# Sums of the probabilities ahead of the values, and scores placed by the kind of block

**Profile.** How to read it: one execution, slowest core, us unless ns; L and a number is a source line. 1 busy time by engine, 2 the same in 40 slices (tenths; PEclk the granted TensorE clock), 3 DMA queues, 4 the chain that set the end, 5 groups by cost and what they waited for, 6 DMA issues and landing times.

```text
span 3302.7 us, 38201 instructions; the slowest of 8 cores (3296.8 to 3302.7 us)
## 1 busy us (share of the span) xinstructions
PE 3205.2 (97%) x12172; PEld 1357.2 (41%) x12172; DVE 1791.7 (54%) x3140; ACT 1010.5 (31%) x1329; POOL 154.6 (5%) x269
## 2 busy tenths in 40 slices
PE   7899999999989999999999999999999999999999
PEld 3343333333333333344444444444444444444444
DVE  5676777767776774155366666556666300435000
ACT  2344644665556775422111111111111000111000
POOL 0010100010000000000010001000000000000000
PEclk9999999999999999999999999999999999999999
DMA  5322032101321001114343234541222322223332
GB/s 166 101 73 71 27 105 94 58 26 52 109 77 58 25 32 53 61 60 145 108 147 130 78 120 143 186 137 60 77 79 91 119 97 78 78 69 112 127 115 88
DMA packets 84642, 299.75 MB, mean 91 GB/s; under 512 B 10080, under 2 KB 10464, under 8 KB 79712
## 3 DMA queue, kind: packets, MB, share of 16 engines
q1 hardware_dynamic: 58336, 215.53, 19.5%
q10 hardware_dynamic: 17152, 50.34, 5.0%
q0 software_dynamic: 8960, 31.46, 2.7%
HBM read 241.71 MB, written 55.57 MB: 90 GB/s over the span
## 4 chain that ended last, share of the span: by engine, by line
PE 91%; ACT 3%; issue 2%; DVE 2%; DMA 1%; ACTq 0%; DVEq 0%; SPq 0%
PE ps L882 37%; PE ps L896 18%; PE ps L742 15%; PE ps L785 7%; PE ps L762 6%; PE ps L806 3%; PE ps L713 2%; ACT mem L974 2%; PE ps L766 1%; PE ps L729 1%; ACT mem L1023 0%; DMA mem<-wu 0%; ACT mem L936 0%; DMA wgq<-mem 0%; DMA mem<-wq 0%
## 5 line engine op out<-in xcount | busy, mean ns | idle before, releaser
L882 PE MATMUL ps<-mem 128*128 128x512 f32 x2816 | 1209.5, 592 | 0.0
L882 PEld LDWEIGHTS ps<-mem 128*128 128x128 f32 x2816 | 535.0, 190 | 673.9 <-issue 673.9
L896 PE MATMUL ps<-mem 128*128 128x512 f32 x1408 | 604.8, 592 | 0.0
L742 PE MATMUL ps<-mem 128*128 128x512 f32 x1152 | 518.9, 603 | 12.5 <-DVE mem L1312 10.9
L1013 ACT ACTIVATE mem<-mem 128x1024 bf16<-128x1024 f32 (+2 forms) x156 | 139.7, 896 | 1004.7 <-DVE mem L1185 1004.7
L896 PEld LDWEIGHTS ps<-mem 128*128 128x128 f32 x1408 | 267.5, 190 | 336.7 <-issue 336.7
L742 PEld LDWEIGHTS ps<-mem 128*128 128x128 f32 x1152 | 214.1, 191 | 299.8 <-issue 298.5
L974 ACT ACTIVATE mem<-ps 128x1024 bf16<-128x1024 f32 (+2 forms) x320 | 287.6, 899 | 100.7 <-PE ps L713 89.5
L1453 DVE TENSOR_TENSOR mem<-mem,ps 128x512 f32<-128x512 f32 x88 | 60.6, 688 | 472.0 <-PE ps L882 440.7
L762 PE MATMUL ps<-mem 64*128 64x512 f32 (+3 forms) x1280 | 297.6, 542 | 7.1 <-ACT mem L952 1.8
L1023 ACT ACTIVATE mem<-ps 128x1024 f32<-128x1024 f32 (+1 forms) x320 | 278.3, 902 | 45.8 <-PE ps L766 40.0
(11 more groups left out here) (97 smaller groups left out, 1877.1 us busy)
## 6 DMA issues: line engine op xcount, KB each, us to landing
mem<-wgq SPq DMA_DIRECT2D x88, 512.0 KB, 3.7
mem<-wuq SPq DMA_DIRECT2D x88, 512.0 KB, 4.6
mem<-wdq SPq DMA_DIRECT2D x32, 1408.0 KB, 7.6
mem<-wq ACTq DMA_DIRECT2D x32, 512.0 KB, 3.6
mem<-wo ACTq DMA_DIRECT2D x32, 512.0 KB, 3.8
mem<-wg SPq DMA_DIRECT2D x18, 512.0 KB, 3.7
mem<-wu SPq DMA_DIRECT2D x18, 512.0 KB, 3.7
wgq<-mem SPq DMA_DIRECT2D x18, 512.0 KB, 2.8
```

The costliest lines, as they stand in the source:

```text
L742: ins = pe.matmul(bank, w[:, i, :], src[:, i, :], start=(i == 0), stop=(i == 7))
L882: ins = pe.matmul(S_p[gi % 2][:, w, :], GW[gi % 2][:, w, i, :], XB[c % 2][:, i, :], start=(i == 0), stop=(i == 7))
L896: ins = pe.matmul(o_bank(di), DW[di % 2][:, i, :], hq[G_IX[c] % 2][:, i, :], start=(i == 0), stop=(i == NHC - 1))
```

**Old kernel.**

- time, median of 3 runs: 3385.61 us (3304.62 to 3432.65)
- the profiled execution's own time: 3304.57 us
- its span, slowest core: 3302.7 us (3296.8 to 3302.7 over the cores)
- granted TensorE clock, by core: 0.994 to 0.996
- PE busy: 3205.2 us, 97%
- DVE busy: 1791.7 us, 54%
- ACT busy: 1010.5 us, 31%
- POOL busy: 154.6 us, 5%
- chain of waits, share of PE: 91%
- PE busy, attention stage from 160 to 1360 us, per 100 us: 90.55 to 98.95 us

**Task.**

```python
xn = _layernorm(x)
q, k, v = xn @ Wq + bq, xn @ Wk + bk, xn @ Wv + bv     # 16 query heads, 4 key heads of 64
attn = softmax(where(causal, q @ k.T / 8, NEG_INF))
s = _layernorm_affine(attn @ v) @ Wo + bo
g = silu(fp4_linear(silu(fp4_linear(xn, w_gate)) * fp4_linear(xn, w_up), w_down))
return x + s * g
```

**Change tried.** In each block the sums of the probabilities are issued ahead of the products with the values, and take over the wait for the exponentials or the mask; ScalarE copies the denominators first. `score_places` now names a slot for each score of a block: `a` ahead of the first logits, `m` between the two logits, `e` behind them, `v` between sums and values, `f` and `g` inside the projection. The number of scores of a block stays; with two scores and a K, Q or O projection they go from `a`, `e` to `a`, `f`; with three and no projection from `a`, `m`, `e` to `a`, `e`, `v`; with four and such a projection from `a`, `m`, `e`, `f` to `a`, `e`, `f`, `g`. ScalarE does at most one piece of quantising ahead of its copies of the numerators and denominators and the rest behind, and VectorE spreads its pieces over all scores of the block. The functions that estimate the engines' times for `place_pieces` count the same scores as before; those lines are left out.

```diff
@@ -115,9 +115,13 @@
 def score_places(blk):
 
     sc = scores_of(blk)
-    inside = sc[-1:] if len(sc) > 2 and blk in FILL else []
-    front = sc[:len(sc) - len(inside)]
-    return front, inside
+    if blk in FILL and FILL[blk][0] != "V":
+        slots = {0: "", 2: "af", 3: "aef", 4: "aefg"}[len(sc)]
+    elif blk in FILL:
+        slots = {0: "", 2: "ae", 3: "aef", 4: "amef"}[len(sc)]
+    else:
+        slots = {0: "", 2: "ae", 3: "aev", 4: "amev"}[len(sc)]
+    return dict(zip(slots, sc))
 
 
 def sc_tile(c, s):
@@ -278,13 +282,13 @@
 
 XUSE = [("N", 0), ("N", 1)] + [("S", p, s) for p in range(2) for s in range(4)] + [("M", 0)]
 for _blk, (_pair, _b) in enumerate(BLOCKS):
-    _front, _inside = score_places(_blk)
-    XUSE += [("S", q, s) for q, s in _front]
+    _at = score_places(_blk)
+    XUSE += [("S", *_at[k]) for k in "amev" if k in _at]
     if _b == 0 and _pair + 1 < PAIRS:
         XUSE.append(("M", _pair + 1))
     if _blk in LN_STEP and LN_STEP[_blk][1] == 4:
         XUSE.append(("N", LN_STEP[_blk][0]))
-    XUSE += [("S", q, s) for q, s in _inside]
+    XUSE += [("S", *_at[k]) for k in "fg" if k in _at]
 XUSE.append(("N", LN_NO["A", 3]))
 X_NO = {u: i for i, u in enumerate(XUSE)}
 SC = [u[1:] for u in XUSE if u[0] == "S"]
@@ -721,7 +725,7 @@
             pe.wait_ge(rm_v, SC_NO[pair, n_steps(pair // NP) - 1] + 1)
             pe.transpose(X_p[:, 0, 0:128], mx[pair % 2], ident).then_inc(x_pe, 1)
 
-        def project(g, bank, inside):
+        def project(g, bank, at):
             kind, c, o = g
             if kind == "V":
                 pe.wait_ge(wv_in, 16)
@@ -730,9 +734,8 @@
                                     start=(i == 0), stop=(i == 7))
                     if i == 7:
                         ins.then_inc(pj_pe, 1)
-                    if i == 3:
-                        for pair, s in inside:
-                            score(pair, s)
+                    if i == 3 and "f" in at:
+                        score(*at["f"])
                 return
             w = w_tile(g)
             src = QA[c % 2] if kind == "O" else XB[c % 2]
@@ -742,9 +745,10 @@
                 ins = pe.matmul(bank, w[:, i, :], src[:, i, :], start=(i == 0), stop=(i == 7))
                 if i == 7:
                     ins.then_inc(pj_pe, 1)
-                if i == 3:
-                    for pair, s in inside:
-                        score(pair, s)
+                if i == (2 if "g" in at else 3) and "f" in at:
+                    score(*at["f"])
+                if i == 5 and "g" in at:
+                    score(*at["g"])
 
         def logits(g):
             B, e = divmod(g, 2)
@@ -776,10 +780,6 @@
             for e in range(2):
                 g = 2 * B + e
                 kt, off = k_tile(c, 2 * b + e)
-                if b < 2:
-                    pe.wait_ge(mk_g, 4 * pair + 2 * b + e + 1)
-                else:
-                    pe.wait_ge(e_a, g + 1)
                 for j in range(4):
                     f = (p % 2) * 128 + 32 * j
                     ins = pe.matmul(V_p[32 * j:32 * j + 32, off:512], v_t[:, kt, f:f + 32],
@@ -801,6 +801,10 @@
             for e in range(2):
                 g = 2 * B + e
                 off = k_tile(c, 2 * b + e)[1]
+                if b < 2:
+                    pe.wait_ge(mk_g, 4 * pair + 2 * b + e + 1)
+                else:
+                    pe.wait_ge(e_a, g + 1)
                 for h in range(2):
                     j = 2 * h + e
                     ins = pe.matmul(D_p[32 * j:32 * j + 32, off:512], ones[:, 0:32], probs[g % 4][:, h, off:512],
@@ -815,7 +819,7 @@
                 ln_stats(1)
             if n >= 4:
                 evicted(FIRST[n - 4])
-            project(g, pj_bank(g), [])
+            project(g, pj_bank(g), {})
             if n >= 8:
                 for _ in range(spread(8, 6, n - 8)):
                     score(*early.pop(0))
@@ -828,23 +832,27 @@
         logits(1)
         for B in range(NBLK):
             pair, b = BLOCKS[B]
-            front, inside = score_places(B)
-            if front:
-                score(*front[0])
+            at = score_places(B)
+            if "a" in at:
+                score(*at["a"])
             if B + 1 < NBLK:
                 logits(2 * B + 2)
-            for x in front[1:-1]:
-                score(*x)
+            if "m" in at:
+                score(*at["m"])
             if B + 1 < NBLK:
                 logits(2 * B + 3)
-            if len(front) > 1:
-                score(*front[-1])
+            if "e" in at:
+                score(*at["e"])
             if b == 0:
                 pe.wait_ge(vv_g, PJ_V["V", pair // NP, 3])
+            sums(B)
+            if "v" in at:
+                score(*at["v"])
+            elif b == 0 and pair + 1 < PAIRS:
+                max_rows(pair + 1)
             values(B)
-            if b == 0 and pair + 1 < PAIRS:
+            if "v" in at and b == 0 and pair + 1 < PAIRS:
                 max_rows(pair + 1)
-            sums(B)
             if B in LN_STEP and LN_STEP[B][1] == 4:
                 ln_stats(LN_STEP[B][0])
             if B in FILL:
@@ -854,7 +862,7 @@
                 elif g[0] != "O":
                     pe.wait_ge(nm_v, 4 * (LN_NO["X", g[1]] + 1))
                 pe.wait_ge(e_a, min(2 * B + 4, 2 * NBLK))
-                project(g, pj_bank(g), inside)
+                project(g, pj_bank(g), at)
 
         gi = di = 0
         for kind, c in FFN:
@@ -869,7 +877,7 @@
                         for o in range(8):
                             if o >= 2:
                                 pe.wait_ge(pj_a, PJ_NO["O", 3, o - 2] + 1)
-                            project(("O", 3, o), o_bank(o), [])
+                            project(("O", 3, o), o_bank(o), {})
                     pe.wait_ge(g_in[gi % 2], 32 * (gi // 2 + 1))
                     if gi >= 2:
                         pk, pc, ph = G_SEQ[gi - 2]
@@ -1019,15 +1027,15 @@
             off = k_tile(pair // NP, 2 * b + e)[1]
             ac.wait_ge(s_pe, g + 1)
             if B >= 2:
-                ac.wait_ge(av_pe, B - 1)
+                ac.wait_ge(va_pe, B - 1)
             ac.activation(probs[g % 4][:, :, off:512], S_p[e][:, :, off:512], AF.Exp).then_inc(e_a, 1)
 
         tk = [0, 0, 0]
 
-        def follow(n):
+        def follow(n, most=99):
 
             tk[0] += n
-            while True:
+            for _ in range(most):
                 if tk[2] < NA and 6 * tk[2] - 5 <= min(tk[0], 6 * tk[1] + 2):
                     absolutes(tk[2])
                     tk[2] += 1
@@ -1067,30 +1075,31 @@
         follow(sum(EARLY_PIECES) - tk[0])
         for B in range(NBLK):
             pair, b = BLOCKS[B]
-            front, inside = score_places(B)
-            if front:
-                score_copy(*front[0])
+            at = score_places(B)
+            if "a" in at:
+                score_copy(*at["a"])
             if B + 1 < NBLK:
                 exp(2 * B + 2)
             if B - 1 in FILL and FILL[B - 1][0] == "O":
                 store_s(FILL[B - 1])
-            for x in front[1:-1]:
-                score_copy(*x)
+            if "m" in at:
+                score_copy(*at["m"])
             if B + 1 < NBLK:
                 exp(2 * B + 3)
-            if len(front) > 1:
-                score_copy(*front[-1])
-            if B > 0:
-                follow(PIECES[B - 1])
+            if "e" in at:
+                score_copy(*at["e"])
+            follow(PIECES[B - 1] if B > 0 else 0, 1)
+            if "v" in at:
+                score_copy(*at["v"])
             if b == 0 and pair + 1 < PAIRS:
                 max_copy(pair + 1)
             if b == n_blocks(pair // NP) - 1:
-                ac.wait_ge(va_pe, B + 1)
+                ac.wait_ge(av_pe, B + 1)
                 if pair > 0:
                     ac.wait_ge(at_v, pair)
+                ac.activation(den, D_p, AF.Copy).then_inc(dc_a, 1)
+                ac.wait_ge(va_pe, B + 1)
                 ac.activation(num, V_p, AF.Copy).then_inc(vc_a, 1)
-                ac.wait_ge(av_pe, B + 1)
-                ac.activation(den, D_p, AF.Copy).then_inc(dc_a, 1)
             if B == 0:
                 load_x(2)
             if B == 16:
@@ -1104,8 +1113,14 @@
                 if k >= 10 and LN[L][0] == "A":
                     for i in range(4 * (k - 10), 4 * (k - 10) + 4):
                         gain(LN[L][1], i)
-            for x in inside:
-                score_copy(*x)
+            if B not in FILL:
+                follow(0)
+            if "f" in at:
+                score_copy(*at["f"])
+            if B in FILL:
+                follow(0)
+            if "g" in at:
+                score_copy(*at["g"])
             if B in FILL:
                 evict(FILL[B])
         for i in range(4):
@@ -1352,7 +1367,6 @@
 
         def normalize(pair):
             c, p = divmod(pair, NP)
-            ve.wait_ge(vc_a, pair + 1)
             ve.wait_ge(dc_a, pair + 1)
             ve.transpose(tr_t, den)
```

(21 more changed lines are left out.)

**Estimate beforehand.** TensorE was taken to bound the attention stage, idling in front of scores for ScalarE's copies. 18 us saved less 5 us for tile-shape switches made it 13 us faster than 3304.6 us: 3291 us, range 3266 to 3314 us.

**Effect.** The kernel now needs 1.2% more time.

The changed kernel took 3356.07 us (median of 6 runs, 3337.55 to 3360.1), the kernel before 3357.78 us (median of 6 runs, 3304.62 to 3855.23) beside it. The ratio of the comparable runs is 1.0123, with a 95% interval of 1.007 to 1.0176: the change makes the kernel slower by about 1.2%. The medians hide this, because some executions of either kernel run on one die or both at a lower granted clock and take some per cent longer, and the ratio leaves those out. Their median is 3333.4 us after the change. It is 3300 us in the profiled execution of before, and 3300.5 us in later runs of before beside four of the experiments.

The account below looks back on a forecast made before the run.

Parts of the forecast that it names:

- the swap of sums and values: In each block: it moves the same products, should cost nothing, and lets ScalarE copy the sums under the values.
- at most 54 us can be won: Attention stage: removing TensorE's idle time in front of the scores wins at most about 54 us, 1.6% of 3304.6 us.
- the 52.2 us in the row it rests on: Profile row for score products at L713: TensorE waits 65 times, 0.8 us each, for ScalarE's copy out of the scores' banks.
- A moved score finds the banks free: In projections: 3.7 us of TensorE work lie on each side of a score, against about 1 us for a copy.
- The 18 us: Score waits in the attention stage: a third of the 52.2 us taken as saved, since many waits stay.
- The switch of tile shape: Scores amid projections: 0.32 us to the next product against 0.23 us next to logits; 48 times 0.1 us is 5 us.
- The strongest way to the other side: ScalarE's queue: moved copies and leftover pieces delay evictions, logits wait 0.5 us in 48 blocks, nothing won back; 3325 us.

**Why the prediction was wrong: faster was forecast, and the moved scores made it slower.**

The forecast was 3291 us, 3266 to 3314 us, 13 us faster. The kernel is slower, by a ratio of 1.0123 (1.007 to 1.0176): its undisturbed cores take 3333.4 us against 3300 us, its fastest execution 3337.55 us. **The main cause is the move of the second score of 38 blocks from behind the logits into the projection.** With these scores put back and everything else left as changed, the ratio, measured on another chip beside the kernel before, is 1.0015 (0.9979 to 1.0052), and 18.7 us of the 28.1 us by which the attention stage had grown on the core compared come back. The move costs in two ways that could be told apart, waits for copies that stand behind quantising work and the breaking of the projections, and the swap of sums and values adds a third, smaller part.

1. *TensorE bounds the stage, its idle time stands in front of the scores, and at most 54 us can be won.* The first two hold. Both kernels have TensorE at 94 to 95% of the stage (1247.4 of 1322.4 us after). The bound was close to the 52.2 us in the row it rests on, but it counted only waits for copies of scores. The same banks have other uses, and the waits that come from these rose by 20 us (those of the transpose of the row maxima from 1.4 to 14.7 us), while those of scores for copies of scores fell from 51.5 to 40.8 us.

2. *A moved score finds the banks free, since ScalarE is idle for long in a projection, and 18 us are saved.* This is the step that failed. The 18 us were a third of the waits, taken by judgement. The idle time was real, 172.3 and 143.6 us in front of two groups of evictions, and the moved scores did mostly start without a wait; what was late was their copy, and with it the score that came next. The idle time was read as time in which ScalarE could take any work. It was time in which ScalarE stood at one instruction of an ordered queue. Ahead of the new copy now stood a quantising piece that waits for its load of weights. Before, in these blocks, such a piece stood behind both copies, and its wait fell into the projection, where it cost nothing. The waits for loads also doubled, from 26 to 30 us on each core to 62 to 66 us, and with the second scores put back they were 26 to 32 us again. On the core compared, scores waited 2.9 and 3.4 us at two places behind such pieces, and 5.5 us at a third, where the score had been moved between sums and values; the clock was at 1.2 GHz for up to 6.8 us around the ends of these waits. At the second place the late copy was that of the layer norm's sums, not of a moved score. With the quantising pieces put behind the copies, the stage lost 12.0 us of idle and 3.3 us of clock, and the kernel stood at 1.0043 (1.0016 to 1.0071). The Trainium skill, page "Perfetto Trace Analysis", section "Sequencer Loop", lists the wait for semaphores as a step of an instruction already in the queue; the trace agrees, with an idle ScalarE held for 8.04 us in front of a 0.58 us copy whose input was ready.

3. *The switch of tile shape costs 0.1 us a score, 5 us in all.* The right mechanism at half its size. The number was taken from the spacing behind one score; measured from the first to the last product of a projection a score costs 0.49 us, against 0.22 us behind the logits, so 0.27 us each and 10 us for 38. Putting the 38 back took 8.9 us of work off TensorE.

4. *The swap of sums and values moves the same products and costs nothing.* Wrong by 4 to 7 us. With the old score places the swap alone took undisturbed cores from 3301.9 to 3309.0 us; undoing it in the changed kernel took them from 3333.4 to 3329.4 us. The transpose of the row maxima stayed between the two, so it now had 1.05 us of sums ahead of it where it had had 1.9 us of values, and the copy of the last score takes 1.02 us and starts late. The swap was priced by what it moves and not by what stands between. With the transpose put behind the values its wait passed to the next score, 13.6 us, and idle did not fall; only work did, by 5 us, and with it the undisturbed cores, to 3328.2 us. I read this as a chain of score, copy, transpose, copy, score through one pair of banks that is short as a whole, not in one link.

5. *The strongest way to the other side: the copy of a moved score and the pieces stand in front of the eviction, logits wait 0.5 us in each of 48 blocks, and the kernel takes 3325 us.* The right queue, the wrong victim. Logits waited for evictions little more than before (2.7 us against 1.8 us at the most frequent one). The piece stood in front of the copy, not the copy in front of the eviction. It is luck that 3325 us is near the 3333.4 us measured, and its own sum, 24 us on 3304.6 us, gives 3329 us. The range ended at 3314 us for want of that step.

The changed order of the pieces in the two queues is no cause without the new places: alone it gave 0.9979 (0.9949 to 1.0008). Nor is the 0.81 clock on pairs of cores, which the kernel before shows as well. The parts that the experiments give are 14 us for copies behind pieces, 9 us of broken projections and 4 to 7 us for the swap. They come to 27 to 30 us against 28.1 us on the core compared and 30 us in the median over the undisturbed cores, on two chips; what the change did win by wider spacing is within that difference and was not isolated. It also stays open by which path the moved scores doubled the waits for loads. Waits of 3.4 and 3.6 us were left with the old places, for copies behind such pieces too: the order before was not free of them either.

**What to carry to other kernels.**

Idle time of an engine with an ordered queue is not free for new work: before moving an instruction into it, look at which instruction the engine stands at, what that waits for, and whether the new one will be queued ahead of it or behind it; here one reordering of the queue gave back half of the 28.1 us. A small product of another tile shape belongs beside products of its own shape, and its price is read over the whole run of products that it breaks. When two pieces of work are swapped, price the interval that a third one between them depended on.

**What the runs showed of the hardware.**

- Breaking a projection (eight f32 products of shape 128*128, 16 instructions of 128x512 in the trace) with one pair of 64*128 bf16 products lengthened it from 6.54 to 7.03 us (median of 48), with two pairs to 7.51 us (median of 4), by the starts of its first and last instruction. The same pair between logits of its own shape and the products behind them cost 0.22 us.
- A granted clock of 0.81 hit pairs of cores, not whole dies: in the profiled execution after the change cores 4 and 5 had it for about 152 us between 110 and 270 us while cores 6 and 7 of their die did not, and they ended 3358.2 and 3351.9 us against 3328.3 and 3335.0 us. The Trainium skill, page "TensorE: Matmul & The Clock Gate", section "Seeing it yourself", describes a limiter that takes the whole die to 13/16 of the clock; the level agrees with the measured 0.8125, the extent does not, and here the measurement decides. In the feed-forward stage, with TensorE busy for all of 1860 us, core 6 of before was granted 1.00; on another chip the same stage of a changed kernel was granted 0.93 to 0.95.
- One chip ran the kernel before at 3300 us on its undisturbed cores, another at 3386.2 us on its fastest core, so times are to be compared only with runs beside them.
